# Four stages of a one-core network reordered: mixer, routing, scan front and sinkhorn ranks

**Profiler page.** How to read it: one execution, slowest core, us unless ns; L and a number is a source line. 1 busy time by engine, 2 the same in 40 slices (tenths; PEclk the granted TensorE clock), 3 DMA queues, 4 the chain that set the end, 5 groups by cost and what they waited for, 6 DMA issues and landing times. The chain is left out here.

```text
span 3416.5 us, 32162 instructions
## 1 busy us (share of the span) xinstructions
PE 2781.2 (81%) x10146; PEld 1390.8 (41%) x10146; DVE 1909.6 (56%) x3754; ACT 1407.2 (41%) x2163; POOL 947.5 (28%) x695
## 2 busy tenths in 40 slices
PE   2288989999999799999788867683999999469517
PEld 1144445555555544444344452352333333147403
DVE  7876422222222565655544459013777777489786
ACT  1134331111111266666544420332577777436404
POOL 0046650000000000000132310303799999400005
PEclk6589999999999799999878979896999999779658
DMA  2011210000000275455200030111000000100001
GB/s 55 12 42 47 66 53 0 0 0 0 0 0 0 77 154 147 136 148 140 59 1 1 1 101 0 40 50 42 21 1 1 10 0 1 34 2 1 1 0 31
DMA packets 107454, 126.05 MB, mean 37 GB/s; under 512 B 22283, under 2 KB 60300, under 8 KB 107052
## 3 DMA queue, kind: packets, MB, share of 16 engines
q1 hardware_dynamic: 105260, 120.13, 13.5%
q0 software_dynamic: 2048, 4.20, 0.4%
HBM read 108.55 MB, written 14.16 MB: 36 GB/s over the span
## 5 line engine op out<-in xcount | busy, mean ns | idle before, releaser
L2499 PE MATMUL dots_x<-all_xt,delta_wE 128*128 128x512 f32 x768 | 366.7, 613 | 3.7 <-DVE dots_g L2594 2.3
L2484 POOL TENSOR_TENSOR dots_pr<-dots_g 128x512 f32<-128x512 f32 (+2 forms) x96 | 305.6, 3206 | 56.0 <-DVE dots_g L2594 48.3
L1038 DVE SCALAR_TENSOR_TENSOR attn_sim<-attn_sc,attn_mask 128x512 f32<-128x512 f32 (+3 forms) x256 | 125.7, 491 | 317.0 <-PE attn_sc L964 313.9
L964 PE MATMUL attn_sc<-attn_q,attn_xb 128*128 128x512 f32 (+3 forms) x768 | 295.0, 486 | 0.0
L975 PE MATMUL attn_op<-attn_sim,attn_v 128*128 128x512 f32 (+3 forms) x768 | 295.0, 486 | 0.0
L1324 DVE TENSOR_TENSOR grp_h<-grp_sq,grp_cb 128x512 f32<-128x512 f32 x256 | 176.6, 692 | 192.3 <-ACT grp_sq L1212 171.0
L1152 PE MATMUL grp_po<-grp_h,grp_down 128*128 128x512 f32 x512 | 266.1, 602 | 7.7 <-DVE grp_h L1324 7.7
L1144 PE MATMUL grp_ph<-all_xt,grp_up 128*128 128x512 f32 x512 | 264.0, 598 | 0.5 <-ACT grp_sg L1228 0.5
L2591 DVE TENSOR_TENSOR dots_m<-dots_x,dots_sg 128x512 f32<-128x512 f32 x256 | 173.7, 688 | 137.9 <-PE dots_x L2499 131.9
L1206 ACT ACTIVATE grp_r<-grp_ph 128x512 f32<-128x512 f32 x272 | 162.4, 597 | 187.0 <-PE grp_ph L1144 185.4
L2499 PEld LDWEIGHTS dots_x<-all_xt,delta_wE 128*128 128x128 f32 x768 | 136.1, 190 | 235.1 <-issue 140.0
(11 more groups left out here) (630 smaller groups left out, 4991.5 us busy)
## 6 DMA issues: line engine op xcount, KB each, us to landing
grp_cb<-grp_combine SPq DMA_DIRECT2D x512, 128.0 KB, 3.2
mix_cb<-top_weights SPq DMA_DIRECT2D x64, 256.0 KB, 3.2
cap_xs<-cap_zero SPq DMA_DIRECT2D x7, 320.0 KB, 5.1
experts_xe<-cap_xs SPq DMA_DIRECT2D x7, 320.0 KB, 3.4
all_x<-in_L_attn_x_dram SPq DMA_DIRECT2D x4, 512.0 KB, 4.8
cap_w<-in_L_ffn_W_dram SPq DMA_DIRECT2D x1, 2048.0 KB, 8.8
cap_ys<-experts_yo SPq DMA_DIRECT2D x8, 256.0 KB, 2.3
delta_h<-all_xn SPq DMA_DIRECT2D x1, 2048.0 KB
```

Of the source, the lines that this page charges most:

```text
L964: nc.tensor.matmul(sc[k % SC][:, 0:w], xb[:, m * P:(m + 1) * P], q[:, par, n0:n0 + w], start=True, stop=True).then_inc(s_mm, 1)
L2484: nc.gpsimd.tensor_tensor(slot[w % SLOTS][:, at:at + n], a_, b_, ALU.mult).then_inc(pool_ready, 1)
L2499: nc.tensor.matmul(bank(n, sh)[:], wE[:, 1 - k % 2, a, sh], XTj[:, k // 2, par::2], start=True, stop=True).then_inc(u_mm, 1)
```

**Starting point.**

| what | value |
|---|---|
| median of three runs | 3418.68 us |
| profiled execution: its own time, its span | 3418.24 us, 3416.5 us |
| busy share TensorE, VectorE, ScalarE, GpSimd | 81%, 56%, 41%, 28% |
| mean granted TensorE clock | 0.893 of full speed |
| mixer: one batch's 28 rank operations on VectorE | 6.5 us (152.12 to 158.64) |
| mixer: `take_masks` of the first batch begins, of the second begins | 45.03 us, 162.68 us |
| scan front of batch 1: delta copied, first product of the states | 1779.80 us, 1807.25 us |
| sinkhorn: place of the last maxima known, ranks complete | 3320.08 us, 3342.68 us |

**Computes.**

```python
# L0_attn: clipped scan in both directions
A = -jnp.clip(jnp.exp(A_log), -10.0, -0.01)
def step(h, x_t):
    h = jnp.clip(h * A[None] + x_t[:, :, None] * Bm[None], -10.0, 10.0)
    y = jnp.einsum('bid,id->bi', h, C)
    return (h, y)
...
# L0_ffn: top 2 of 8 experts
probs = jax.nn.softmax(xf @ gate_w + gate_b, axis=-1)
gates, expert_idx = jax.lax.top_k(probs, K)
h = jax.nn.relu(jnp.einsum('nc,ech->neh', xf, w1) + b1)
expert_out = jnp.einsum('neh,ehc->nec', h, w2) + b2
...
# L2_attn: selective scan, 16 states
dA = jnp.exp(d_t[:, None, None] * A)
dB = d_t[:, None, None] * B_t[:, None, :]
h = h * dA + x_t[:, :, None] * dB
y_t = jnp.einsum('bdn,bn->bd', h, C_t)
...
# L3_ffn: each expert takes its 128 best tokens of a batch
competitive_gates = sinkhorn(gate_logits)
vals, idx = jax.lax.top_k(jnp.swapaxes(competitive_gates, -1, -2), M)
...
outputs = jnp.einsum('ebmd,edf->ebmf', routed, experts)
outputs = outputs * jnp.transpose(gate_values, (2, 0, 1))[..., None]
routed_back = jnp.zeros_like(x).at[b_idx, routed_indices].set(vals_bmed)
```

**Patch.** Mixer: the steps of the walk at which the next batch is prepared are set earlier. The largest values of the first batch come from TensorE transposes and one VectorE maximum in place of a GpSimd reduction, its gains from ScalarE, and the statistics of the second batch stand ahead of the first scans. One test asks whether a batch has any entry to correct, and skips the loop over parties and the last additions if not. The walk over whole rows is two small loops in place of unrolled tests of mask bits. The routing rank is five operations over 8 x 8 comparisons in place of 28. The residual is added by halves.

Selective scan: VectorE reads C out of PSUM ahead of the deltas, two of its four steps; the exponential and the product for the chunk states stand ahead of the cumulative decays; the first two exponentials and spreads of the states move from behind the front into it, ahead of the z projections.

Sinkhorn: a place is split into row and tile; ranks come from one 128-column comparison per pair (eight pairs in one instruction) times a small table by tile, 32 matmuls in place of 256; the table of places is 128 long in place of 1024.

```diff
-    LAST_TURN, NORM_IN, PROJECT, MIXED, GATES, STD, TURN_IN, LOGITS, EXP, REACH, SPREAD_W = 1, 2, 4, 9, 10, 13, 15, 18, 21, 20, 27
+    LAST_TURN, NORM_IN, PROJECT, MIXED, GATES, STD, TURN_IN, LOGITS, EXP, REACH, SPREAD_W = 1, 2, 4, 6, 8, 10, 12, 15, 17, 17, 23
...
-                    ins.then_inc(out_mm, 1)
+                        if t % TPG == TPG - 1:
+                            ins.then_inc(out_mm, 1)
...
+                def largest_of_first():
+                    pe.wait_ge(reach_ready, 1)
+                    for g in range(NSEG):
+                        ins = nc.tensor.transpose(ph[0][:, g * P:(g + 1) * P], reach[:, g].rearrange("p c d -> p (c d)"), ident[:])
+                    ins.then_inc(reach_mm, 1)
+                    pe.wait_ge(highest_ready, 1)
+                    for g in range(NSEG):
+                        ins = nc.tensor.transpose(ph[1][0:1, g * P:(g + 1) * P], highest[:, g:g + 1], ident[:])
+                    ins.then_inc(highest_mm, 1)
...
                         for k in range(CT):
                             gates(0, k)
+                        largest_of_first()
                 output(0)
...
+                act.wait_ge(scanned, 1)
+                for k in range(NSEG):
+                    ins = nc.scalar.activation(G[:, k, 0:SEQ], S[:, k, LEAD:], ACT.Copy, scale=gain[:, k % CT:k % CT + 1])
+                ins.then_inc(gained, 1)
...
+                nc.gpsimd.memset(lower[:], 0.0).then_inc(tables, 1)
+                pool.wait_ge(tables, 2)
+                for e in range(1, E):
+                    nc.gpsimd.memset(lower[:, e, 0:e], 1.0)
                 nc.gpsimd.memset(q[:, 2 * CT * C // 2:SEQ // 2], 0.0).then_inc(tables, 1)
-                largest(0)
                 largest(1)
...
-                    dve.wait_ge(most_ready, b + 1)
+                    found_most = (ph[1] if b == 0 else most)[0:1].rearrange("p (s c d) -> p s c d", c=NCHUNK, d=DS)
                     if b == 0:
-                        dve.wait_ge(tables, 2)
-                    c.link(stt(flags[:], most[0:1].rearrange("p (s c d) -> p s c d", c=NCHUNK, d=DS), BOUND * 0.999, place[:], ALU.is_gt, ALU.mult))
-                    c.link(redu(total[:], flags[:].rearrange("p s c d -> p s d c"), AX.X, ALU.add))
-                    stt(several[:], total[:], float(SEVERAL), bit[:], ALU.is_ge, ALU.mult).then_inc(ch, 1)
+                        dve.wait_ge(tables, 3)
+                        dve.wait_ge(highest_mm, 1)
+                    else:
+                        dve.wait_ge(most_ready, b)
+                    c.link(stt(flags, found_most, BOUND * 0.999, place[:], ALU.is_gt, ALU.mult))
+                    c.link(redu(total[:], flags.rearrange("p s c d -> p s d c"), AX.X, ALU.add))
+                    ts(several[:], total[:], float(SEVERAL), None, ALU.is_ge).then_inc(ch, 1)
                     c.link(stt(found[:], total[:], float(SEVERAL), total[:], ALU.is_lt, ALU.mult))
                     c.n += 1
                     dve.wait_ge(ch, c.base + c.n)
-                    redu(mask_f[:, 1:], several[:], AX.X, ALU.add).then_inc(ch, 1)
+                    redu(any_f[:], several[:].rearrange("p s d -> p (s d)"), AX.X, ALU.add).then_inc(ch, 1)
                     stt(begin[:], found[:], 0.0, first_code[:], ALU.is_gt, ALU.mult).then_inc(ch, 1)
-                    c.n += 2
+                    nc.vector.tensor_copy(rows[:], several[:].rearrange("p s d -> p (s d)")).then_inc(ch, 1)
+                    c.n += 3
                     dve.wait_ge(ch, c.base + c.n)
-                    redu(mask_f[:, 0:1], mask_f[:, 1:], AX.X, ALU.add).then_inc(ch, 1)
+                    nc.vector.tensor_copy(any_several[:], any_f[:]).then_inc(ch, 1)
                     tt(left[:, 0].rearrange("p (s d) -> p s d", d=DS), found[:], begin[:], ALU.add).then_inc(ch, 1)
                     c.n += 2
                     dve.wait_ge(ch, c.base + c.n)
-                    nc.vector.tensor_copy(masks[:], mask_f[:]).then_inc(ch, 1)
-                    c.n += 1
...
                     dve.sem_inc(apart, 1)
                     dve.sem_inc(traced[b], 1)
-                    none_pending()
...
+                    first = dve.value_load(codes[0:1, 0:1], min_val=0, max_val=LAST_CODE)
+                    with dve.If(first > 0):
+                        none_pending()
+                        with dve.Fori(0, ENTRIES // PARTY) as party:
...
+                        for i in range(QUAD):
+                            add_pending(b, i)
+                            dve.wait_ge(bounded[b], ENTRIES // QUAD * (QUAD + 1) + i + 1)
+
+                        dve.sem_inc(apart, 1)
+                    with dve.Else():
+                        dve.sem_inc(traced[b], ENTRIES // QUAD)
+                        dve.sem_inc(bounded[b], ENTRIES // QUAD * (QUAD + 1) + QUAD)
+
+                    dve.wait_ge(bounded[b], ENTRIES // QUAD * (QUAD + 1) + QUAD)
+                    any_row = dve.value_load(any_several[0:1, 0:1], min_val=0, max_val=ENTRIES)
...
+                            with dve.Fori(0, DS) as d:
+                                row = dve.value_load(rows[0:1, bass.ds(k * DS + d, 1)], min_val=0, max_val=1)
+                                with dve.If(row > 0):
+                                    correct_row(b, k, d)
 
                                     dve.sem_inc(apart, 1)
                                 with dve.Else():
-                                    dve.sem_inc(fix[b], 3 * QUAD)
+                                    dve.sem_inc(fix[b], 3)
+
+                            dve.sem_inc(apart, 1)
...
                 def add_mixed(b):
-                    dve.wait_ge(out_mm, b + 1)
                     for half in range(2):
+                        dve.wait_ge(out_mm, 2 * b + half + 1)
                         xt = X[:, b * TPB + half * TPG:b * TPB + (half + 1) * TPG]
                         tt(xt, po[half][:].rearrange("p (t c) -> p t c", c=C), xt, ALU.add).then_inc(x_added, 1)
...
-                    descending_rank(nc, c, rank, tmp, ex, E)
+                    mine = ex[:].unsqueeze(3).to_broadcast([P, TPB, E, E])
+                    other = ex[:].unsqueeze(2).to_broadcast([P, TPB, E, E])
+                    tt(above[:], other, mine, ALU.is_gt).then_inc(ch, 1)
+                    tt(equal[:], other, mine, ALU.is_equal).then_inc(ch, 1)
+                    c.n += 2
+                    dve.wait_ge(ch, c.base + c.n)
+                    c.link(tt(equal[:], equal[:], lower[:].unsqueeze(1).to_broadcast([P, TPB, E, E]), ALU.mult))
+                    c.link(tt(above[:], above[:], equal[:], ALU.add))
+                    c.link(redu(rank[:], above[:], AX.X, ALU.add))
...
+                statistics_in(1)
                 for k in range(NSEG):
                     scan(0, k)
                 reaches(0)
-                statistics_in(1)
-                gains(0)
                 normalise_in(1)
+                dve.wait_ge(reach_mm, 1)
+                redu(highest[:], ph[0][:].rearrange("p (g r) -> p g r", r=P), AX.X, ALU.max).then_inc(highest_ready, 1)
                 take_masks(0)
+                dve.wait_ge(gained, 1)
                 corrections(0)
                 gated(0)
...
                     route(b - 1)
+                    if b + 1 < BATCH:
+                        normalise_in(b + 1)
                     gains(b)
                     take_masks(b)
-                    if b + 1 < BATCH:
-                        normalise_in(b + 1)
                     corrections(b)
                     gated(b)
...
+
+                def spread(b, n):
+                    k = b * N + n
+                    if k >= 2:
+                        pe.wait_ge(G_ready, k - 1)
+                    nc.tensor.matmul(cb[n % 2][:], selC[:, n], C3[:, b % 2], start=True, stop=True).then_inc(bc_mm, 1)
...
                         if u == 1:
-                            pe.wait_ge(C_ready, b + 1)
+                            pe.wait_ge(C_read, b + 1)
                         if u >= 2:
                             pe.wait_ge(x_copied, 2 * (m - 1))
...
+                    if b == 0:
+                        pe.wait_ge(made, 31)
+                    spread(b, 0)
+                    spread(b, 1)
                     if b:
                         for n in range(4, 8):
...
+                def decay(b, n):
+                    k = b * N + n
+                    if k >= 2:
+                        act.wait_ge(EB_ready, k - 1)
+                    act.wait_ge(diff_copied, b + 1)
+                    nc.scalar.activation(E[:, n % 2], dsb[:], ACT.Exp, scale=negA[:, n:n + 1]).then_inc(E_ready, 1)
...
-                    act.wait_ge(diff_mm, b + 1)
-                    nc.scalar.activation(dsb[:], tp[1][:], ACT.Copy).then_inc(diff_copied, 1)
                     act.wait_ge(wa_done, b + 1)
                     if b:
                         act.wait_ge(W2_ready, b)
                     nc.scalar.activation(wa[:], wa[:], ACT.Exp).then_inc(wa_exp, 1)
```

(133 more changed lines are left out.)

12 lines of the change are left out of this document (1 added, 11 removed).

**Predicted.** The prediction took each stage's changed work to lie on a chain the next engine waits for, with TensorE near its limit later in the mixer. Gains of 16 + 17 + 25 = 58 us gave 3360 us, range 3342 to 3382.

**After the run.** Run time went down by 2.4%.

The kernel takes 3333.59 us (median of 8 runs, 3328.83 to 3349.45) where the kernel before takes 3417.53 us (8 runs, 3413.89 to 3420.02): a ratio of 0.976 with a 95% interval of 0.9744 to 0.9775, 84 us less. The forecast was 3360 us, with 3342 to 3382 as range; the direction is right, the gain was forecast 26 us too small. The profiled execution took 3337.05 us over a span of 3335.3 us; busy shares are now 83% for TensorE, 56% for VectorE, 42% for ScalarE and 28% for GpSimd, and TensorE's mean granted clock is 0.9.

What follows compares the result with a forecast made beforehand.

Steps and rivals of the forecast that it cites:

- Sinkhorn, forecast 16 us: Sinkhorn stage: 21.29 us of comparisons give way to 4.9 us plus some 2 us; shorter place scan gives about 2 us.
- nothing runs beside VectorE there: Sinkhorn stage: VectorE works alone, so what is removed counts in full towards the 16 us gain.
- Scan, forecast 17 us: Selective scan: earlier read of C, earlier chunk states and two states in the front together gain 17 us.
- 4 to 5 us from each of four batches: Selective scan: gain per batch, estimated from the first product's 7.21 us wait for GpSimd behind ScalarE's exponential.
- Mixer, forecast 25 us: Mixer: shorter VectorE work in the batches, less what the earlier steps cost, gains 25 us in all.
- VectorE's part: Mixer: gated result comes about 6 us earlier in the first batch and 14 us earlier in the second.
- TensorE is near its limit: Mixer after the second gated result: TensorE busy 57.52 of 70 us and 75.94 of 88, so later savings count partly.
- the deduction for the earlier steps: Mixer: cost where TensorE reaches earlier steps before the batch is ready, taken off within the 25 us, without its own size.
- The strongest other side: Mixer: TensorE stops 25 us more in each of three walks, clock falling; 75 us lost, 3436 us; slower given chance 0.015.

**Why the gain was larger than forecast.**

The kernel became 84 us faster (3417.53 to 3333.59 us, ratio 0.976) where 58 us had been forecast. The main cause is the selective scan: its edits alone, in the kernel before, gave 3369.82 us, some 51 us less; in the trace of the whole change the scan is 45 us shorter, and 47 with the stages up to the sinkhorn's. It had been forecast at 17. The same scan code took 318.6, 314.6 and 314.7 us in three traces that hold it, against 363.2 before.

- **Sinkhorn, forecast 16 us: right.** The sum was 21.29 us of comparisons out, about 7 us of shorter ones, splitting and matmuls in, and 2 us of the place table. The stage became 17.3 us shorter. The four wide comparisons took 4.62 us and the place table 0.42 in place of 2.29. That nothing runs beside VectorE there was put too strongly, as TensorE works for 12.25 of the 23 us in which the ranks were made before; but its products only follow the comparisons, so each of these counted in full.

- **Scan, forecast 17 us: the mis-sized term.** The step that failed was to take "4 to 5 us from each of four batches" from one wait alone, VectorE's 7.21 us for GpSimd at the first product of the states. That wait was priced nearly right: from the scan over the chunk states to the third product, the first that still waits for GpSimd, the four batches became 14.3 us shorter. What stands ahead of it, the front from delta to the scan over the chunk states, had no term of its own, and it shrank by 26.8 us (70.5 to 43.6); the walk behind shrank by 8.5 more, and 5.8 were added ahead of the deltas. Three things were left out.
  - TensorE's stops ahead of that, in the front. In batch 2 it stood 4.17 us for C (the factors with which the states are read out) and 1.38 us for the chunk-state weights, both on the chain to the chunk states. With the late read of C put back the whole kernel lost 8.5 us again (its interval overlaps that of the whole change, but the fronts grew by 16.4 us, of which 9.0 came back elsewhere), with the late weights 11.6.
  - The clock. In the fronts of before the granted clock was 0.75 to 0.81, behind those stops; after the change it is 0.78 in the first batch, 0.92 in the second and 1.00 in the last two. Unused products put into the two stops of the kernel before, with nothing reordered, raised it to 0.98 to 1.00 in the last two and made the kernel about 10 us faster (3408.32 us, ratio 0.997, 0.996 to 0.9979). The Trainium skill, page "TensorE: Matmul & The Clock Gate", section "A second HAM failure mode: psum-queue depth-cycling", tells of a kernel whose short stops between groups of products let the clock swing between its levels, at a loss of throughput; the granted 0.75 to 0.81 here agrees with it.
  - The walk itself. Two exponentials, and two of the products that spread C over the partitions, moved into the front save not only the wait at the first product: with them put back behind the z projections the third to fifth products waited 1.63, 1.54 and 2.99 us for TensorE's spreads, the fifth came 17.5 us behind the scan over the chunk states in place of 11.6, and the kernel lost 16.4 us, about the whole of the 17 that had been forecast for the scan.

  The sum of the three undone singly, 36.5 us, is less than the 47 to 51 that they gain together. The traces show where part of a loss came back: with the late read 5.2 us ahead of the deltas and 3.8 in the walk, with the two states behind again 3.6 between one batch and the next delta. How the remaining 10 to 14 us divide among the parts wasn't measured and stays open.

- **Mixer, forecast 25 us: 18 came.** VectorE's part was right: the gated result of the first batch comes 6.2 us earlier (6 forecast), that of the second 16.5 us (14 forecast). That TensorE is near its limit from there on was right too: VectorE then waits 27.10 and 25.25 us (before, at most 6.83), and the stage ends only 18.1 us earlier. What failed is the size of the deduction for the earlier steps, made without a number. With the old steps put back in the changed kernel it took 3323.47 us (ratio 0.9729, 0.9713 to 0.9745, against 0.976, 0.9744 to 0.9775), 10.6 us less, with the mixer ending 7.6 us earlier: 18.1 + 7.6 is about the 25 of the forecast. With the earlier steps TensorE stops 4.58 us for the gated result in place of 0.39, and 13.79 us in place of 10.57 for GpSimd, which leaves the walk to take the next batch's largest values; the two make 7.4 us.

- **The strongest other side**, 75 us lost because TensorE reaches the earlier steps too soon and stops with the clock falling, was right in kind and much too large: the loss is 7.6 us in the mixer, about 10 by the medians. The stop at the gated result is 4.58 us, not 25; that result had come forward by 16.5 us too.

**What to carry to other kernels.**

In a chain of short stages, read the granted clock of the stretch and every stop of TensorE in it, not only the wait at its end: here a stop of 1.37 us cost itself and 1.4 us more in the products behind it, at half clock. What brings an engine's result forward gains only until the next engine is full. Moving the steps at which a full TensorE meets that result has to be tried apart from it: here it cost 8 to 10 us of what the faster VectorE had brought.

**What the runs showed of the hardware.**

TensorE's clock fell behind stops that I had taken for too short to matter. Behind a stop of 1.37 us, with smaller ones of 0.55, 0.29 and 0.17 us in the 8 us before it, the first group of 14 small products still took 1.75 us and the second 3.17; without the stop they take 1.65 and 1.73 us. The granted clock of the second group is 0.50 with the stop and 1.00 without it, the step from the 2.4 GHz level to the 1.2 GHz one. And work that nobody uses can pay: three to five 128x512 products a batch, in waits that stayed, took about 10 us (0.3%) off the whole kernel.
